# Weight halves made during the embedding, the recurrence opened with its keys, and its scales kept on chip

### Which function is being tuned?

```python
h = tok(x)       # gather real and imaginary rows of a table, rotate, @ fte_w, cos/sin positions; rfft over time,
                 # 32 modes mixed by 8 blocks, irfft, + residual, layernorm; gelu MLP 256-1024-256, + , layernorm
h = h + attn(layernorm(h))
h = h + ffn(layernorm(h))        # round(x / act_scale), clip, @ (ternary - 1), * act_scale, + bias

# attn: q, k, v = silu(conv4(x @ W + b)); q and k divided by their norms; alpha, beta = sigmoid(x @ Wa), sigmoid(x @ Wb)
def _step(S, q_t, k_t, v_t, a, b):               # one time step, 64 x 16 states of 16 x 16
    Sk = einsum('bhde,bhe->bhd', S, k_t)
    S = a * S + b * einsum('bhd,bhe->bhde', v_t - a * Sk, k_t)
    return S, einsum('bhde,bhe->bhd', S, q_t)
# outputs normalised by one mean and one variance of each batch and head, over time and the head's 16 values;
# then silu(gate) * (o * gn_scale + gn_bias) @ Wo + bo
```

### What does the change do?

- The embedding also loads the weights of the first MLP product and of the projections (into the modes' buffer, unused until then), and makes their scales, halves and the folded bias between its turns, on all engines but GpSimd; its first 32 turns are unrolled on VectorE, 30 on ScalarE, 22 on TensorE. `layers` is left with three loads before its first work; three more have semaphores of their own.
- In `layers`, stores of the convolutions are waited for one by one, and in the last turn half of them go out on ScalarE's queue.
- The recurrence loads keys first. GpSimd squares them, VectorE sums them, and the roots follow; queries are squared on ScalarE after the scales and summed on TensorE, and their norms are inverted inside the second step. All values are scaled as soon as both scales are there; the second half of the keys is scaled behind the first product.
- In the last tile of the recurrence GpSimd splits the constants of `finish` into parts, one operation a step, and ScalarE totals the tile's first 24 steps; the last 8 are totalled over all groups at once. The last stores go out on two queues.
- The scales are spread over channels by a product with a 0/1 matrix at the end of the recurrence, and stay on chip, as do the constants; `finish` begins with the loads of its first turn.

```diff
+def turns(eng, stages, items, unroll=SLOTS, head=0, between=None):
...
+        if between is not None:
+            between(k)
...
+        whole = mixed_sb[:].rearrange("p h b r m -> p (h b r m)")
+        self.w1_whole = whole[:, 0:H2 * H].rearrange("p (c n) -> p c n", c=H2)
+        self.w1_scaled = whole[:, H2 * H:2 * H2 * H]
+        self.wp_whole = whole[:, 2 * H2 * H:2 * H2 * H + NW]
...
+                sp.dma_start(cols[:], d["cols"]).then_inc(weights_loaded, 16)
+                sp.dma_start(w1_whole, d["w1"].rearrange("(c p) n -> p c n", p=P)).then_inc(weights_loaded, 16)
+                sp.dma_start(wp_whole[:, 0:4 * H2 * D].rearrange("p (k c n) -> p k c n", k=4, c=H2),
+                             d["wp"].rearrange("k (c p) n -> p k c n", p=P)).then_inc(weights_loaded, 16)
+                sp.dma_start(wp_whole[:, 4 * H2 * D:NW].rearrange("p (c n) -> p c n", c=H2),
+                             d["wab"].rearrange("(c p) n -> p c n", p=P)).then_inc(weights_loaded, 16)
...
+                    if k == 6:
+                        dve.wait_ge(weights_loaded, 4 * 16)
+                        dve.wait_ge(w1_by_row, 1)
+                        take_max(0, ALU.min, halves.mins, w1_scaled)
...
+                    elif k == 12:
+                        take_max(1, ALU.min, halves.mins, wp_whole)
+                    elif k == 15:
...
+                    elif k == 27:
+                        dve.wait_ge(w_high, 1)
+                        low = halves.w1[:, 1].rearrange("p c n -> p (c n)")
+                        nc.vector.scalar_tensor_tensor(out=low, in0=w1_scaled, scalar=scale_cols[:, 2, 0:1],
+                                                       in1=halves.w1[:, 0].rearrange("p c n -> p (c n)"), op0=ALU.mult, op1=ALU.subtract)\
+                            .then_inc(halves_ready, 1)
+                    elif k == 31:
+                        dve.wait_ge(w_high, 2)
+                        nc.vector.scalar_tensor_tensor(out=halves.wp[:, 1], in0=wp_whole, scalar=scale_cols[:, 2, 1:2],
+                                                       in1=halves.wp[:, 0], op0=ALU.mult, op1=ALU.subtract).then_inc(halves_ready, 1)
...
+                turns(dve, [(place, 0)], B, FLY, head=32, between=prepare)
+                dve.wait_ge(halves_ready, 3)
...
+                    elif k == 24:
+                        act.wait_ge(scales_known, 1)
+                        nc.scalar.activation(halves.w1[:, 0].rearrange("p c n -> p (c n)"), w1_scaled, ACT.Copy, scale=scale_cols[:, 2, 0:1])\
+                            .then_inc(w_high, 1)
+                    elif k == 28:
...
+                turns(act, [(copy_rows, 0), (copy_modes, 2)], B, FLY, head=30, between=prepare)
...
+                            last = nc.tensor.matmul(p_bias[:, n:n + 1], w1_whole[:, c, n * P:(n + 1) * P],
+                                                    cols[:, b_norm + H2 + c:b_norm + H2 + c + 1], start=(c == 0), stop=(c == H2 - 1))
...
-                sp.dma_start(rows[:], d["rows"]).then_inc(loaded, 16)
-                sp.dma_start(cols[:], d["cols"]).then_inc(loaded, 16)
-                sp.dma_start(bab[:], d["bab"]).then_inc(loaded, 16)
                 sp.dma_start(half[:], d["half"][:, 0:NT]).then_inc(loaded, 16)
-                sp.dma_start(w1_whole, d["w1"].rearrange("(c p) n -> p c n", p=P)).then_inc(loaded, 16)
-                sp.dma_start(w2[:], d["w2"].rearrange("(c p) n -> p c n", p=P)).then_inc(loaded, 16)
-                sp.dma_start(wp_whole[:, 0:4 * H2 * D].rearrange("p (k c n) -> p k c n", k=4, c=H2),
-                             d["wp"].rearrange("k (c p) n -> p k c n", p=P)).then_inc(loaded, 16)
-                sp.dma_start(wp_whole[:, 4 * H2 * D:NW].rearrange("p (c n) -> p c n", c=H2),
-                             d["wab"].rearrange("(c p) n -> p c n", p=P)).then_inc(loaded, 16)
+                sp.dma_start(rows[:], d["rows"]).then_inc(rows_loaded, 16)
+                sp.dma_start(bab[:], d["bab"]).then_inc(rows_loaded, 16)
...
-                step = Steps(dve, w_step)
-                w1_by_row = w1_scaled.rearrange("p (c n) -> p c n", c=H2)
-                for c in range(H2):
-                    step(nc.vector.tensor_scalar(w1_by_row[:, c], w1_whole[:, c], cols[:, b_norm + c:b_norm + c + 1], None, ALU.mult))
...
-                for n, (w, halves) in enumerate(((w1_scaled, w1[:].rearrange("p k c n -> p k (c n)")), (wp_whole, wp[:]))):
-                    step(nc.vector.tensor_scalar(w, w, scale_cols[:, 2, n:n + 1], None, ALU.mult))
-                    step(nc.vector.tensor_copy(halves[:, 0], w))
-                    step(nc.vector.tensor_tensor(halves[:, 1], w, halves[:, 0], ALU.subtract))
-                dve.wait_ge(bias_done, 1)
-                nc.vector.tensor_tensor(bias_up[:], p_h[0][:, 0:HK], cols[:, 0:HK], ALU.add).then_inc(weights_ready, 1)
-                dve.wait_ge(weights_ready, 1)
+                nc.vector.tensor_copy(ident16[:], ident[:]).then_inc(ident_ready, 1)
...
-                        if n == 0:
-                            dve.wait_ge(conv_stored, stored_to(i * (2 * NQ)))
...
+                            act.dma_start(dst.rearrange("k a p t -> p (k a) t"), conv_out[:, n, T:2 * T].rearrange("p (k t) -> p k t", t=TB))\
+                                .then_inc(conv_stored[n], 16)
...
-                    load_first(g)
+                    load_first(1, g, k_loaded)
+                for g in range(GC):
+                    load_first(2, g, v_loaded)
+                for g in range(G):
+                    load_first(0, g, q_loaded)
+                for g in range(GC, G):
+                    load_first(2, g, v_loaded)
...
+                sp.wait_ge(v_scaled, done(NTB * G - 1))
+                sp.wait_ge(k_scaled, done(NTB * G - 1))
+                sp.dma_start(tern.rearrange("p (c n) -> p c n", c=H2), d["ternary"].rearrange("(c p) n -> p c n", p=P)).then_inc(late_loaded, 16)
+                sp.dma_start(rows.rearrange("p (k n) -> p k n", k=2), d["rows2"]).then_inc(late_loaded, 16)
...
+                    nc.gpsimd.tensor_tensor(o[:, 1, g], qk[:, 0, 1, g], qk[:, 0, 1, g], ALU.mult).then_inc(k_squared, 1)
...
+                    if n == 0:
+                        later(nc.gpsimd.tensor_copy(ternf, tern))
+                    elif n == 1:
+                        later(nc.gpsimd.tensor_scalar(ternf, ternf, -1.0, 1.0, ALU.add, ALU.mult))
+                    elif n in (2, 5, 8):
+                        later(nc.gpsimd.tensor_copy(part, ternf))
...
+                        if isinstance(tb, int) and tb == LATE and t >= 8:
+                            if t < 18:
+                                late_rows(t - 8)
+                            else:
+                                late_integers(t - 18)
...
+                def total_early(g):
+
+                    act.wait_ge(o_totalled, done(LATE * G + g - 1))
+                    for kind, func in enumerate((ACT.Copy, ACT.Square)):
+                        last = nc.scalar.activation(unused[:, kind, 0:DH * LAST].rearrange("p (e t) -> p e t", t=LAST), o[:, 1, g, :, 0:LAST], func,
+                                                    accum_out=sums[:, kind, g, LATE:LATE + 1])
+                    last.then_inc(o_totalled, 1)
...
+                def square_q(gs):
+                    for g in gs:
+                        act.wait_ge(q_loaded[g], 16)
+                        nc.scalar.activation(o[:, 0, g], qk[:, 0, 0, g], ACT.Square).then_inc(q_squared, 1)
...
-                act.wait_ge(inverted, done(G - 1))
-                nc.scalar.activation(inv_q[:, 0], early[:, 3, :, 0], ACT.Copy).then_inc(inv_kept, G)
-                tiles(act, segment)
-                with act.Fori(0, G) as g:
-                    total(NTB - 1, g, 1)
+                act.wait_ge(ab_mixed, 2)
+                nc.scalar.activation(k_scale[:], k_scale[:], ACT.Sqrt).then_inc(ab_ready, 1)
+                nc.scalar.activation(v_scale[:], over_alpha, ACT.Sqrt).then_inc(ab_ready, 1)
+                square_q(range(G))
+                tiles(act, segment, unrolled=True)
+                act.wait_ge(o_ready, done(NTB * PAIRS - 1))
+                act.wait_ge(o_totalled, done(NTB * G - 1))
+                nc.scalar.activation(unused[:].rearrange("p k n -> p (k n)").rearrange("p (g e t) -> p g e t", g=G, e=DH),
+                                     o[:, 1, :, :, LAST:TB], ACT.Square).then_inc(last_squared, 1)
...
+                for g in range(G // 2, G):
...
+                    act.dma_start(dst, o[:, 1, g]).then_inc(o_stored[1], 16)
...
-                    if g == G // 2:
-
-                        dve.wait_ge(ab_opened, 3)
-                        nc.vector.scalar_tensor_tensor(out=over_alpha, in0=k_scale[:], scalar=1.0, in1=v_scale[:],
-                                                       op0=ALU.add, op1=ALU.mult).then_inc(ab_mixed, 1)
-                        dve.wait_ge(ab_mixed, 1)
```

(121 more changed lines are left out.)

356 lines of the change are left out of this document (207 added, 149 removed).

### Where does the old version spend its time?

How to read it: one execution, slowest core, us unless ns; L and a number is a source line. 1 busy time by engine, 2 the same in 40 slices (tenths; PEclk the granted TensorE clock), 3 DMA queues, 4 the chain that set the end, 5 groups by cost and what they waited for, 6 DMA issues and landing times. The chain is left out here.

```text
span 3979.8 us, 63042 instructions
## 1 busy us (share of the span) xinstructions
PE 3589.2 (90%) x15663; PEld 2279.0 (57%) x15663; DVE 3291.3 (83%) x4513; ACT 2107.7 (53%) x4289; POOL 2323.3 (58%) x2852
## 2 busy tenths in 40 slices
PE   6748999999999999549999999999999999998598
PEld 5645656556556555325555555555555555665486
DVE  6754767777677677579999999999999999997697
ACT  2204666667666666444455554554544545444464
POOL 6602332332333323158888888888888888765563
PEclk9969999999999999779999999999999999999799
DMA  4510333433433334430011110111111011101784
GB/s 139 159 55 28 74 88 65 80 81 66 82 78 75 86 65 81 79 106 24 24 45 32 32 42 19 45 32 42 32 34 40 21 42 42 21 0 21 240 288 159
DMA packets 651718, 275.04 MB, mean 69 GB/s; under 512 B 549089, under 2 KB 589682, under 8 KB 651634
## 3 DMA queue, kind: packets, MB, share of 16 engines
q1 hardware_dynamic: 638834, 253.17, 25.1%
q10 hardware_dynamic: 8704, 16.78, 1.5%
q0 software_dynamic: 4096, 4.20, 0.7%
HBM read 137.75 MB, written 136.32 MB: 69 GB/s over the span
## 5 line engine op out<-in xcount | busy, mean ns | idle before, releaser
L1300 ACT ACTIVATE scan_S<-scan_S,scan_alpha 128x256 f32<-128x256 f32 x2048 | 789.9, 448 | 865.1 <-DVE scan_Sq L1367 594.9
L1223 POOL TENSOR_TENSOR scan_uk<-scan_u,scan_qk 128x512 f32<-128x512 f32 x1024 | 1105.6, 1101 | 84.6 <-POOL scan_u L1213 79.5
L1477 PE MATMUL scan_S<-scan_uk,scan_ident 128*128 128x512 f32 x2048 | 1027.7, 617 | 92.7 <-POOL scan_uk L1223 57.4
L1489 PE MATMUL scan_p_o<-scan_Sq,scan_ident 128*128 128x256 f32 x4096 | 969.5, 380 | 0.0
L1489 PEld LDWEIGHTS scan_p_o<-scan_Sq,scan_ident 128*128 128x128 f32 x4096 | 780.7, 191 | 324.4 <-issue 244.0
L1357 DVE TENSOR_TENSOR scan_Sk<-scan_S,scan_qk 128x1024 f32<-128x1024 f32 x512 | 626.2, 1223 | 34.1 <-PE scan_S L1477 26.3
L1361 DVE TENSOR_REDUCE scan_r<-scan_Sk 128x64 f32<-128x1024 f32 x512 | 627.0, 1225 | 17.6
L1477 PEld LDWEIGHTS scan_S<-scan_uk,scan_ident 128*128 128x128 f32 x2048 | 344.9, 189 | 512.1 <-POOL scan_uk L1223 406.0
L1367 DVE TENSOR_TENSOR scan_Sq<-scan_S,scan_qk 128x1024 f32<-128x1024 f32 x512 | 621.7, 1214 | 2.0 <-PE scan_S L1477 2.0
L938 PE MATMUL lay_p_y<-lay_w,lay_hid 128*128 128x256 f32 x2048 | 457.2, 381 | 33.0 <-ACT lay_hid L843 33.0
L938 PEld LDWEIGHTS lay_p_y<-lay_w,lay_hid 128*128 128x128 f32 x2048 | 384.1, 190 | 98.3 <-issue 45.9
(11 more groups left out here) (213 smaller groups left out, 4434.0 us busy)
## 6 DMA issues: line engine op xcount, KB each, us to landing
scratch_qkv<-lay_conv_out SPq DMA_DIRECT2D x384, 128.0 KB, 3.4
scan_qk<-scratch_qkv SPq DMA_DIRECT2D x128, 256.0 KB, 2.8
scratch_residual<-emb_x SPq DMA_DIRECT2D x64, 256.0 KB, 2.3
lay_res<-scratch_residual ACTq DMA_DIRECT2D x32, 512.0 KB, 4.0
scratch_hidden<-lay_h SPq DMA_DIRECT2D x32, 512.0 KB, 3.8
scratch_gate<-lay_gate SPq DMA_DIRECT2D x32, 512.0 KB, 4.6
scan_v<-scratch_qkv SPq DMA_DIRECT2D x64, 256.0 KB, 3.8
scratch_o<-scan_o SPq DMA_DIRECT2D x64, 256.0 KB, 4.6
```

The lines of the kernel that those rows point to most:

```text
L1223: nc.gpsimd.tensor_tensor(uk[x][:, gs], us, over_d(1, slot, at, t), ALU.mult).then_inc(uk_ready[x], 1)
L1300: last = nc.scalar.activation(S[x][:, g], S[x][:, g], ACT.Copy, scale=alpha[:, x * GC + g, bass.ds(n, 1)])
L1477: last = nc.tensor.matmul(S[x][:, bank * 2:bank * 2 + 2].rearrange("p g e d -> p (g e d)"), ident[:], uk[x][:, bank * 2:bank * 2 + 2].rear ...
L1489: last = nc.tensor.matmul(p_o[slot][:, 0:2 * G * DH], ident[:], Sq[:, slot, e].rearrange("p t g d -> p (t g d)"), start=(e == 0), stop=(e ...
```

### How fast was the old version?

| | us |
|---|---|
| median of three runs | 3974.92 |
| the profiled execution's own time | 3981.82 |
| its span in the trace | 3979.8 |
| TensorE busy | 3589.2 (90%) |
| VectorE busy | 3291.3 (83%) |
| GpSimd busy | 2323.3 (58%) |
| ScalarE busy | 2107.7 (53%) |
| mean granted TensorE clock, share of full speed | 0.969 |

### What was predicted before the run?

Stages run in sequence with serial openings, bound by TensorE (layers, finish) and VectorE (recurrence), whose steady work stays. Gains of 32, 8 and 30 us sum to 70 us: 3905 us; predicted 3907 us, range 3893 to 3924.

### Did it help?

Faster: a run takes 1.8% less time than it did.

The changed kernel takes 3903.94 us (median of five runs, 3902.26 to 3906.15), the kernel before, on the same chip, 3976.89 us (3974.18 to 3979.73). The ratio is 0.9819, with a 95% interval of 0.9806 to 0.9833: 73 us less. The profiled execution after took 3904.24 us, its span is 3902.5 us, its mean granted clock 0.979.

A forecast was written before the change was run, and what follows sets the result against it.

The forecast's parts named there:

- Opening of `layers`: Start of `layers`: with three small loads left, work starts 36 us sooner; the embedding pays 4 us, so 32 us net.
- Last turn of `layers`: Stores of the convolutions in the last turn of `layers`: the prediction's sum had no term for them.
- Opening of the recurrence: Start of the recurrence: no query work before value scaling, which ends near 1730 us; 10 us less about 2: 8 us.
- The 2 us for the query norms: Second step of the recurrence: inverting the query norms on VectorE there costs about 2 us of the opening's 10.
- End: Last output to gating: part totals and scales kept on chip bring gating from near 3718 us to near 3688: 30 us.
- The term for the stores: End of the recurrence: last output at 3667.1 us in the profile before, output stores expected to end the stage near 3679 us.
- Totals in parts: End of the recurrence: part totals, with scales kept on chip, leave output stores to end the stage; included in the 30 us.
- Constants of `finish` split in the recurrence's last tile: GpSimd's late constants fall into a tile where its preparation of the next tile is missing; little cost taken.
- The other side: Added waits and programs lengthen each of 256 recurrence steps by 0.3 us: 77 us, ending near 3982 us; slower 0.03.

### Why was the prediction right or wrong?

**Main cause.** The kernel became 73 us faster (3976.89 to 3903.94 us) because four serial stretches lost their waiting, or work that an earlier stage could take into its idle time; TensorE, the busiest engine, works as long as before (3589.2 and 3590.5 us). Undone one at a time, the parts lengthen their own stretches by 25.5 us (weights prepared in `layers` again; the whole took 3934.24 us), 24.6 us (the recurrence's end as before; 3931.87 us), 10.4 us (the recurrence opened as before; 3920.66 us) and 5.9 us (convolutions waiting for all stores, and these on one queue; 3911.38 us). That makes 66 us. That the gains add is shown to some 10 us only: the medians of the four whole kernels lie 30, 28, 17 and 7 us above that of the changed kernel, 82 us in all, and the ratios to the kernel before, which ran beside each, make it 71 us.

The other 7 us could be tied to no part. The steady recurrence was 7.4 us shorter in the trace after than in that before, but it took 1878.7 to 1881.7 us in all seven kernels that carry most of the change, whichever part was undone. The trace before owes 7.0 us of it to two stops of VectorE, 3.50 and 3.49 us, in which it waited for nothing that the profile shows; none of the other seven traces has one of that length in the recurrence. Their cause stays open, and so does whether every execution of the kernel before has them: the one traced was itself 5 us above its kernel's median.

**The sum was right for partly wrong reasons.** 3907 us was predicted, from 70 us of gains. Two terms were too large by 5 us each, one too small by 2, and a gain of 6 to 7 us was not in it. With these put right the sum is 69 to 70 us; what is left up to 73 is no more than the scatter of single traces. That the errors nearly cancel is luck.

- *Opening of `layers`, 36 us gained, 4 paid: 32.* The first turn came 34.9 us closer to the stage's start, and the embedding ended 4.0 us later, both as forecast (over all six kernels with early weights it ended 4 to 8 us later). Not foreseen: the 32 turns together became 3.4 us longer, and they were 1285.6 us again, instead of 1288.3, with the weights alone put back. The net is 27 us by the traces before and after, 25.5 us by undoing it. What in the early weights lengthens the turns stays open.
- *Last turn of `layers`, nothing.* The prediction's sum had no term for it. Waiting per buffer looked like a detail of a steady loop, where nobody waits for those stores; in each of the two traces only one convolution is seen to wait for them, that of the last turn, where VectorE has no other work: 12.56 us before and 2.06 after. The stretch became 7.3 us shorter, and it grew by 5.9 us again with the waiting for all stores and the single queue put back. The step that failed was to give this part no term: a wait that the loop's steady state hides is not hidden in its last pass.
- *Opening of the recurrence, 10 us less 2 for the norms: 8.* It gave 10.1 us. The mechanism was right: the values were scaled without the queries ahead of them, and the 6.92 us of waiting between them and the first difference fell away. Two sizes inside it were off and cancelled: the scaling began 28.3 us after the stage's first load where the forecast comes to 31, and took 12.86 us where 10.3 were put in. The 2 us for the query norms did not show: from the first difference to the first output it took 39.6 us after and 39.4 before.
- *End, 30 us: stores to end the stage 12 us after the last output, and gating (the product of the outputs with their gates, which opens the work of `finish`) 21 us after it.* The stores do end the stage, as forecast, with the scales ready long before them, and the 9 us from there to gating came as put in; but the stage ended 18 us after the last output and gating began 27 us after it. The gain at the end was 25 us. The term for the stores was mis-sized: 2.1 MB in pieces of 128 bytes went at 144 GB/s, about 14.5 us, against 11.7 us for the same bytes with the end of before, and the other 4 us pass ahead of the first byte and behind the last one. Even at the faster rate the term would have been near 16 us, an estimate from these two numbers. Putting all eight stores on one queue changed nothing (18.4 against 18.5 us from the start of the last output), so the two queues neither helped nor hurt. The Trainium skill, page "DMA: Bandwidth & Descriptors", section "Issuing engines are not separate DMA queues", says that transfers run on the same 16 DMA engines whichever engine issues them, and that issuing on several saves only issue time; this case's traces agree, by those two numbers.
- *Totals in parts.* They bring the scales forward by 11 us (8.7 us after the last output against 19.5 with late totals), of which the end sees 2.6, because the stores hide the rest. The rest of the end's gain, 22.1 us, is the scales' way through memory that fell away and the splitting of constants with it; the two were not undone apart.
- *Constants of `finish` split in the recurrence's last tile, little.* Right: with them moved back the steady recurrence took 1879.60 us, with them in the last tile 1879.67.
- *The other side, 0.3 us on each of 256 steps: 77 us.* No step became longer: within a tile of 32 steps, two steps take 14.9 us in both traces, and the steady part 1879.67 us after, 1887.05 before.

### What carries over to other kernels?

In a kernel of stages that run one after another, list for each border what the next stage waits for last; moving that work into an earlier stage that has idle time pays most of its length (here 35 us gained for 4 us there and 3 us that were not foreseen), and such gains add, here to within some 10 us. Read the last pass of each loop apart from its steady state: a shared wait that costs nothing in the loop can stand open there (here 12.56 us of waiting, worth 6 to 7 us of the stretch). When a round trip is taken away, the next limit, here the last stores, decides what is left of the gain, so size that one with its own bytes and rate first.

### What did the hardware show that was not expected?

The same 2.1 MB from chip to memory, in the same pieces of 128 bytes and to the same rows, ran at 174 to 217 GB/s in the kernel with the old end and at 144 GB/s in those with the new one, on one queue or two; the stores of the tile before, some 220 us earlier, differ in the same way, so the work that the new end adds is not the reason. Nothing that the traces show tells why, and placement in memory is a guess that was not tried.

Stretches that no edit touched scattered: the embedding, the same in six kernels, ended between 244.58 and 248.45 us, and the turns of `layers` took 1287.38 to 1290.13 us in them. So a difference of some 3 us in a single trace is not to be read as an effect of an edit elsewhere.

In the kernel before, VectorE stood still twice in the recurrence for 3.5 us behind no wait that the profile shows; no other trace here has such a stop there. Two such stops make as much of a difference between two traces as a whole part of this change, so a difference in a steady stretch is to be followed down to single steps before it is given a cause.
